# Cross-attention outputs stored whole and loaded back by head and column, and the maxima turned on VectorE

**Profiler page.** How to read it: one execution, slowest core, us unless ns; L and a number is a source line. 1 busy time by engine, 2 the same in 40 slices (tenths; PEclk the granted TensorE clock), 3 DMA queues, 4 the chain that set the end, 5 groups by cost and what they waited for, 6 DMA issues and landing times.

```text
span 665.8 us, 17025 instructions
## 1 busy us (share of the span) xinstructions
PE 622.6 (94%) x6822; PEld 268.1 (40%) x6822; DVE 549.0 (82%) x652; ACT 547.2 (82%) x1092; POOL 277.9 (42%) x490
## 2 busy tenths in 40 slices
PE   6966998999999999999999999999999999999998
PEld 4744552333333333333333333333333333333487
DVE  6973776999999999999999999999999999974041
ACT  5744667999999999999999999999999999996453
POOL 3033533584257426642754284438342722270100
PEclk9997997999999999999999999999999999998899
DMA  8997992555454253426243624362525242000001
GB/s 297 327 314 268 290 331 103 102 112 140 127 132 99 52 132 94 101 51 169 57 104 63 168 62 105 62 172 52 113 55 125 52 101 51 3 2 2 1 25 42
DMA packets 47354, 77.52 MB, mean 116 GB/s; under 512 B 9871, under 2 KB 32439, under 8 KB 47274
## 3 DMA queue, kind: packets, MB, share of 16 engines
q1 hardware_dynamic: 45140, 71.27, 40.5%
q10 hardware_dynamic: 2134, 5.14, 2.3%
HBM read 49.54 MB, written 26.53 MB: 114 GB/s over the span
## 4 chain that ended last, share of the span: by engine, by line
PE 62%; DVE 18%; ACT 8%; DMA 5%; issue 4%; SPq 1%; POOL 0%; ACTq 0%; POOLq 0%; DVEq 0%
PE ps L1358 24%; DVE mx_part L1035 16%; PE ps L1340 13%; PE ps L1292 12%; ACT pt L892 7%; PE ps L1198 2%; PE ps L1206 2%; PE ps L1398 2%; PE ps L1411 2%; DMA k_scr<-pt 1%; DMA b_pj<-in_L_ffn_b_proj 1%; PE ps L1189 1%; PE ps L1317 1%; SPq L436 1%; DMA mx_scr<-mx_bf 1%
## 5 line engine op out<-in xcount | busy, mean ns | idle before, releaser
L1035 DVE TENSOR_REDUCE mx_part<-ps 128x2 f32<-128x800 f32 (+1 forms) x512 | 482.2, 987 | 53.7 <-PE ps L1292 43.2
L892 ACT ACTIVATE pt<-ps 128x512 f32<-128x512 f32 (+1 forms) x832 | 451.9, 596 | 54.4 <-PE ps L1340 41.1
L1358 PE MATMUL ps<-pt,v_op 128*32 128x256 f32 (+1 forms) x3328 | 269.9, 396 | 7.8 <-issue 7.8
L1292 PE MATMUL ps<-k_op,q_ops 54*128 54x400 bf16 (+1 forms) x1024 | 174.5, 338 | 0.0
L1340 PE MATMUL ps<-q_ops,k_op 54*128 54x256 bf16 (+1 forms) x1664 | 164.4, 276 | 6.4 <-ACT pt L892 1.8
L1358 PEld LDWEIGHTS ps<-pt,v_op 128*32 128x32 f32 (+1 forms) x3328 | 66.7, 108 | 102.3 <-ACT pt L892 52.6
L1340 PEld LDWEIGHTS ps<-q_ops,k_op 54*128 54x128 bf16 (+1 forms) x1664 | 57.1, 96 | 104.0 <-ACT pt L892 82.3
L1292 PEld LDWEIGHTS ps<-k_op,q_ops 54*128 54x128 bf16 x1024 | 49.5, 93 | 121.5 <-issue 60.6
L637 POOL CAST mx_bf<-mx_t 8x128 bf16<-8x128 f32 x32 | 9.0, 282 | 184.5 <-ACT mx_t L858 173.3
L659 POOL TENSOR_TENSOR o_inv<-work,one_neg 128x8 f32<-128x8 f32 x32 | 52.8, 1649 | 21.1 <-ACT work L873 18.5
L1198 PE MATMUL ps<-work,w_qkv 128*128 128x512 f32 (+1 forms) x64 | 29.9, 550 | 4.2 <-ACT pt L788 3.6
(11 more groups left out here) (164 smaller groups left out, 442.8 us busy)
## 6 DMA issues: line engine op xcount, KB each, us to landing
k_scr<-k_pool SPq DMA_DIRECT2D x24, 400.2 KB, 5.6
k_op<-k_scr SPq DMA_DIRECT2D x64, 150.1 KB
k_op<-k_scr SPq DMA_DIRECT2D x64, 100.1 KB
v_scr<-v_op SPq DMA_DIRECT2D x8, 768.0 KB
q_ops<-q_scr SPq DMA_DIRECT2D x128, 48.0 KB
v_in<-v_scr SPq DMA_DIRECT2D x8, 768.0 KB
k_pool<-k_scr SPq DMA_DIRECT2D x7, 800.5 KB, 7.6
work<-in_ctx ACTq DMA_DIRECT2D x6, 768.0 KB
```

Source lines behind the costliest of these rows:

```text
L892: act.activation(pt[0:r, slot, hb * BANK:(hb + 1) * BANK], bank(step_bank(g, t, hb))[0:r, :], ACT.Exp).then_inc(exp_done, 1)
L1035: nc.vector.tensor_reduce(mx_part[:, g % 2, :, pr, qt, n], ps[:, 2 * (c % 2):2 * (c % 2) + 2, 0:hi - lo], AX.X, ALU.max).then_inc(s1_done, 1)
L1292: m = nc.tensor.matmul(outs[hb], q1_op[half(hb, 0, KR), slot, pr, qt * P:(qt + 1) * P], kv_k[half(hb, 0, KR), slot, pr, lo:hi], start=(arm ...
L1358: m = nc.tensor.matmul(bank(PV_BANK)[32 * h:32 * h + 32, 0:S], v_op[0:r, g, t, h, :], pt[0:r, (KT * g + t) % 4, (h % 2) * BANK + (h // 2) ...
```

**Old kernel.**

- median of 3 runs: 663.78 us (660.85 to 668.55)
- profiled execution, time and span: 667.78 us, 665.8 us
- TensorE busy (share of span): 622.6 us (94%)
- VectorE busy: 549.0 us (82%)
- ScalarE busy: 547.2 us (82%)
- GpSimd busy: 277.9 us (42%)
- DMA: 77.52 MB, mean 116 GB/s
- chain that ended last: PE 62%, DVE 18%, ACT 8%, DMA 5%, issue 4%

**Computes.**

```python
B, S, D, KEYS, NH, HD = 8, 256, 128, 1601, 16, 8     # F = 512, LoRA rank 16, 8-bit fake quantisation

def block(x, ctx, mask, g_xattn, g_ffn, ...):
    q = split_heads(layernorm(x) @ Wq + bq)           # [8, 16, 256, 8]
    k, v = split_heads(ctx @ Wk + bk), split_heads(ctx @ Wv + bv)   # [8, 16, 1601, 8]
    attn = softmax(q @ k.T / sqrt(HD) + mask)
    x = x + tanh(g_xattn) * (join_heads(attn @ v) @ Wo + bo)
    h = gelu(qat_lora_linear(layernorm(x), W_fc, b_fc, A_fc, B_fc))
    return x + tanh(g_ffn) * qat_lora_linear(h, W_proj, b_proj, A_proj, B_proj)

def qat_lora_linear(x, W, b, A, B):
    scale = max(abs(W)) / 127
    return x @ (clip(round(W / scale), -128, 127) * scale).T + b + 2 * (x @ A.T) @ B.T
```

**Change tried.** The output of each unit goes whole from o_raw to a DRAM scratch. Once a batch it comes back by eight loads, one for each head column d: numerators in one tile, denominators in another, with partition = 16 d + head. For that v_op holds eight columns of ones instead of one, so that the denominator stands in eight rows, and the output projection's weights are loaded once in the same order of rows. VectorE takes the reciprocal of the denominators at the start of the third unit of the next batch, GpSimd multiplies, and the projection stands in that unit's ninth step. No output passes through TensorE transposes any more. The maxima are turned by a VectorE transpose of 32x32 blocks behind the first chunk of the next unit, with mx_t now 128x32, and stored by four DMAs instead of one. The last batch's outputs are loaded, divided by VectorE and projected behind the third batch of the feed forward.

```diff
-    MX_STEP, O_STEP, OT_STEP, Y_STEP = 3, 4, 8, 11
+    INV_STEP, Y_STEP = 0, 8
     PREPARE = 9
...
             ORDER += [("s", g_, t_ + 2, 0), ("s", g_, t_ + 2, 1)]
-            if t_ == MX_STEP:
-                ORDER.append(("m", g_))
-            if t_ == O_STEP:
-                ORDER.append(("o", g_))
-            if g_ == 0 and t_ == OT_STEP:
-                ORDER.append(("b",))
-            if g_ == 0 and t_ == Y_STEP:
+            if g_ == 2 and t_ == Y_STEP:
                 ORDER.append(("y",))
...
         half_neg = sb("half_neg", [P, B * QT], fp32)
-        one_neg = sb("one_neg", [P, QT, HG], fp32)
         ln_sum = sb("ln_sum", [P, B * QT], fp32)
...
         mx_part = sb("mx_part", [P, 2, 2, PR, QT, RANGES], fp32)
-        mx_neg = sb("mx_neg", [P, 2, HG * QT], fp32)
-        mx_t = sb("mx_t", [HG * QT, 2, P], fp32)
-        mx_bf = sb("mx_bf", [HG * QT, 2, PARTS, P], bf16)
+        mx_neg = sb("mx_neg", [P, 2, 32], fp32)
+        mx_t = sb("mx_t", [P, 2, 32], fp32)
+        mx_bf = sb("mx_bf", [P, 2, PARTS, 32], bf16)
         q_first = sb("q_first", [P, 2, PARTS, BANK], bf16)
...
         w0 = 0
-        oT = work[:, w0:w0 + S]
+
+        od = sb("od", [P, 2, S], fp32)
+        o_num, o_den = od[:, 0, :], od[:, 1, :]
+        w_o2 = work[:, w0:w0 + D]
         w0 = w0 + S
...
         o_raw = work[:, o_rest:o_rest + 2 * S].rearrange("p (b s) -> p b s", b=2)
-        o_q = work[:, o_rest + 2 * S:o_rest + 2 * S + QT * D].rearrange("p (t d) -> p t d", t=QT)
+        oT = work[:, o_rest + 2 * S:o_rest + 3 * S]
         blT_pj = sb("blT_pj", [RANK, D], fp32)
-        o_inv = sb("o_inv", [P, QT, HG], fp32)
         inv_s = sb("inv_s", [P, 4], fp32)
...
         m0_scr = nc.dram_tensor("m0_scr", [PARTS, KEYS], bf16, kind="Internal").ap()
+        o_scr = nc.dram_tensor("o_scr", [2, G, P, S], fp32, kind="Internal").ap()
         v_scr = nc.dram_tensor("v_scr", [B, P, KT, D], fp32, kind="Internal").ap()
...
                 sp.wait_ge(mx_split, 4 * (u + 1))
-                sp.dma_start(mx_scr[par], mx_bf[:, par, :, :]).then_inc(mx_stored, 16)
-                sp.wait_ge(mx_stored, 16 * (u + 1))
+                for a in range(P // 32):
+                    sp.dma_start(mx_scr[par, :, :, 32 * a:32 * a + 32], mx_bf[32 * a:32 * a + HG * QT, par, :, :]).then_inc(mx_stored, 16)
+                sp.wait_ge(mx_stored, 64 * (u + 1))
                 for hb in range(2):
...
+            def store_o(u):
+
+                sp.wait_ge(o_done, u + 1 + 4)
+                if u % G == 0 and u >= 2 * G:
+                    sp.wait_ge(od_loaded, 16 * HD * (u // G - 1))
+                sp.dma_start(o_scr[u // G % 2, u % G], o_raw[:, u % 2, :]).then_inc(o_stored[u % 2], 16)
+
+            def load_o(n_):
+
+                for p in range(2):
+                    sp.wait_ge(o_stored[p], 16 * G // 2 * n_)
+                sp.wait_ge(oT_ready, n_)
+                heads = o_scr[(n_ - 1) % 2].rearrange("g (h n r) s -> (g h) n r s", h=HG, n=4)
+                for d in range(HD):
+                    sp.dma_start(od[NH * d:NH * (d + 1), :, :], heads[:, 0:2, d, :]).then_inc(od_loaded, 16)
+
+            def load_wo():
+
+                for d in range(HD):
+                    sp.dma_start(w_o2[NH * d:NH * (d + 1), :],
+                                 io["L0_xattn_Wo"].rearrange("(h d) n -> d h n", d=HD)[d]).then_inc(wo2_loaded, 16)
+
             for u in range(G * B):
...
                         load_v(i)
-                    sp.wait_ge(o_done, G * i + g + 1)
+                    store_o(u - 1)
                     if g == 0:
...
                     load_unit(i, g)
+                elif u:
+                    store_o(u - 1)
                 if u + 1 < G * B:
                     load_max(u + 1)
+                if u > G and u % G == 1:
+                    load_o(u // G)
                 if u == 0:
...
                     store_q(u + 1)
+                if u == 1:
+                    load_wo()
                 if u == 3:
...
+            store_o(G * B - 1)
+            load_o(B)
+
             def store_out(b, p):
...
             nc.gpsimd.memset(half_neg[:, :], -0.5)
-            nc.gpsimd.memset(one_neg[:, :, :], -1.0)
             link(nc.gpsimd.memset(ones_m[:, :], 0.0))
...
             nc.gpsimd.memset(x_all[:, 0:QT, :], 0.0).then_inc(work_set, 1)
-            nc.gpsimd.memset(work[:, o_rest:o_rest + 2 * S + QT * D], 1.0).then_inc(work_set, 1)
+            nc.gpsimd.memset(oT, 1.0).then_inc(oT_ready, 1)
...
                 link(nc.gpsimd.memset(v_op[:, lo:hi, :, :, :], 0.0))
-                link(nc.gpsimd.memset(v_op[:, lo:hi, :, :, HD:HD + 1], 1.0))
+                link(nc.gpsimd.memset(v_op[:, lo:hi, :, :, HD:2 * HD], 1.0))
...
-            def normalise(u, slot):
-
-                turned = o_t.rearrange("p (t j r) -> p t j r", t=QT, j=HG)
-                pool.wait_ge(o_ev, u + 1)
-                link(nc.gpsimd.tensor_tensor(o_inv[:, :, :], turned[:, :, :, HD], one_neg[:, :, :], ALU.pow))
-                if slot == 0:
-                    pool.wait_ge(oT_ps, u // G + 1)
-                nc.gpsimd.tensor_tensor(o_q[:, :, HG * HD * slot:HG * HD * (slot + 1)].rearrange("p t (j d) -> p t j d", j=HG),
-                                        turned[:, :, :, 0:HD], o_inv[:, :, :].unsqueeze(3).to_broadcast([P, QT, HG, HD]),
-                                        ALU.mult).then_inc(o_norm, 1)
+            def normalise(n_):
+
+                pool.wait_ge(o_inv_ready, n_)
+                pool.wait_ge(y_ps, n_)
+                nc.gpsimd.tensor_tensor(oT, o_num, o_den, ALU.mult).then_inc(oT_ready, 1)
...
                 u = G * i + g
-                if g == 1:
+                if g == 3:
                     add_y(i)
...
                     split_max(u + 1, (g + 1) % 2)
-                normalise(u, (g - 1) % G)
+                if g == 2 and i:
+                    normalise(i)
                 if not (last and g == G - 1):
...
                     spread_v(i + (g + 1) // G, (g + 1) % G)
-                if g == 1:
+                if g == 3:
                     center(i)
...
-                if n == MX_AT:
-                    act.wait_ge(mxT_ps, 1)
-                    act.activation(mx_t[:, 0, :], bank(7)[0:HG * QT, 0:P], ACT.Copy).then_inc(mx_ev, 1)
                 if n == MX_AT + 1:
                     act.wait_ge(mx_split, 4)
-                    act.dma_start(mx_scr[0], mx_bf[:, 0, :, :]).then_inc(mx_stored, 16)
+                    for a in range(P // 32):
+                        act.dma_start(mx_scr[0, :, :, 32 * a:32 * a + 32], mx_bf[32 * a:32 * a + HG * QT, 0, :, :]).then_inc(mx_stored, 16)
                 if n == MX_AT + 3:
-                    act.wait_ge(mx_stored, 16)
+                    act.wait_ge(mx_stored, 64)
                     for hb in range(2):
...
-            def take_max(u, bank_):
-                act.wait_ge(mxT_ps, u + 1)
+            def take_o(u, par):
+
+                act.wait_ge(pv_done, KT * (u + 1) + 4)
                 if u > 1:
-                    act.wait_ge(mx_split, 4 * (u - 1))
-                act.activation(mx_t[:, u % 2, :], bank(bank_)[0:HG * QT, 0:P], ACT.Copy).then_inc(mx_ev, 1)
-
-            def take_o(u, par):
-
-                act.wait_ge(pv_done, KT * (u + 1) + 4)
+                    act.wait_ge(o_stored[par], 16 * (u // 2))
                 act.activation(o_raw[:, par, :], bank(PV_BANK)[:, 0:S], ACT.Copy).then_inc(o_done, 1)
-
-            def take_turned(i, g, bank_):
-
-
-                u = G * i + g
-                act.wait_ge(o_turned, u + 1)
-                act.wait_ge(o_norm, u + 1)
-                if g == 1:
-                    act.wait_ge(mid_ready, i + 1)
-                act.activation(o_t, bank(bank_)[:, 0:S], ACT.Copy).then_inc(o_ev, 1)
-
-            def take_oT(n_, bank_):
-                act.wait_ge(oT_ps, n_ + 1)
-                act.activation(oT, bank(bank_)[:, 0:S], ACT.Copy).then_inc(oT_ready, 1)
...
                 act.wait_ge(y_ps, n_ + 1)
-                act.wait_ge(o_norm, G * n_ + 2)
+                if not isinstance(n_, int) or n_:
+                    act.wait_ge(mid_ready, n_)
                 act.activation(o_t, bank(bank_)[:, 0:QT * D], ACT.Copy, scale=tgates[:, 0:1]).then_inc(y_ev, 1)
...
                         take_o(G * i + g - 1, (g - 1) % 2)
-                    if t == O_STEP + LOOK:
-                        take_turned(i, g, ring_bank(("o", g)))
-                    if g == 0 and t == OT_STEP + LOOK:
-                        take_oT(i, ring_bank(("b",)))
-                    if g == 1 and t == Y_STEP + LOOK - KT:
+                    if g == 2 and t == Y_STEP + LOOK:
                         take_y(i, ring_bank(("y",)))
-                    if t == MX_STEP + LOOK and not (last and g == G - 1):
-                        take_max(G * i + g + 1, ring_bank(("m", g)))
...
+            def turn_max(u):
+
+                dve.wait_ge(mx_ready, u + 1)
+                if u > 1:
```

(156 more changed lines are left out.)

**Estimate beforehand.** The prediction took three nearly full engines as the bound, with VectorE becoming the floor. From 663.8 us it took 15 us for 31 shorter units and 2 us at the end, giving 647 us, range 638 to 660.

**After the run.** The edit hardly moved the run time (+0.49%).

The change made nothing faster: median 666.16 us (660.33 to 677.10, 20 runs) against 662.09 us (659.59 to 668.55, 20 runs), a ratio of 1.0049 with a 95% interval of 1.0027 to 1.0071: half a per cent slower. The ratio leaves out two executions of the kernel after, of 672.33 and 677.10 us, that ran in a slower state. The predicted 647 us and its range of 638 to 660 both missed. The two profiled executions have the same span, 665.8 us, so the traces show how gains and losses cancel; the one of the kernel before took 667.78 us, near the upper end of its runs, so the half per cent itself is not to be looked for in them.

A forecast was written before the change was run, and what follows sets the result against it.

The forecast's parts named there:

- TensorE is relieved: In each attention unit, TensorE was to lose about 0.85 us of work, falling from 15.45 to 14.6 us.
- VectorE becomes the floor: In attention, VectorE rises from 14.96 to 15.3 us a unit, period 15.5 to 15.6; 15 us saved in 31 units.
- a unit's two turns of outputs: In each attention unit, removing TensorE's two turns of outputs was to save 2 x 0.30 us of its work.
- The reciprocal at 0.1 to 0.2 us a unit: In attention, VectorE's new 128x256 reciprocal, once per batch, was estimated to add 0.1 to 0.2 us per unit.
- The way back of the maxima: In each unit: VectorE's transpose adds 0.2 us, TensorE's 0.27 us turn goes; nothing in the sum for the stores.
- The rival: In attention, late output loads or maxima stores stall everything: 4 us a batch, 675 us; slower by over 1%, chance 0.06.
- The end of the kernel: After attention, last outputs' turn goes and memory round trip hides behind feed-forward matmuls: 2 to 3 us less.
- Both waits named: At the kernel's end, TensorE's 0.51 us wait at the last outputs' turn and 1.24 us before the fourth batch's widening disappear.

**Why the prediction was wrong.**

The main cause: the maxima now leave by four narrow stores instead of one, and they reach TensorE too late once a batch. The saving itself was there. The attention runs in units of one batch and four heads, four units a batch. Four units in a row that no stall touches take 62.52 us instead of 64.50, and over the 29 units measured that is worth 16.2 us; but 22.0 us of new stalls ate it (the lower clock behind them included), 12.6 of them in the second unit of each batch, where TensorE stands still for the maxima. With only one of the four stores issued the kernel took 653.80 us, a ratio of 0.9839 (0.9785 to 0.9892) against the kernel before, where the change as it stands has 1.0049 (1.0027 to 1.0071); no other single edit gave more. With VectorE's reciprocal cut to one column and GpSimd's key split moved behind the maxima as well, it took 644.49 us, ratio 0.9721 (0.9651 to 0.9791). The outputs' round trip through memory was in both.

Point by point:

- **TensorE is relieved, VectorE becomes the floor, and a unit takes 15.5 to 15.6 us, 0.5 less: right in its total, by errors that offset each other.** The undisturbed units take 15.63 us on average (62.52 / 4) instead of 16.12, and VectorE is busy for 15.31 of them, where 15.3 was forecast. But TensorE fell to 15.0 us, not to 14.6: the forecast took 0.30 us, the duration of one, for each of a unit's two turns of outputs, while 34 of them had kept the engine busy for 7.5 us, 0.22 each, since they overlap. Its load fell by 0.56 us a unit, not by 0.85. The reciprocal cost more than forecast, and the units without it came out shorter: 15.07 us, with VectorE busy 14.86 and TensorE 14.82, level with each other. Only in the third unit, with the reciprocal, does VectorE stand clearly above (16.65 against 15.55). So VectorE as the floor is shown for that unit alone, and that the mean unit was hit is in part luck.
- **The reciprocal at 0.1 to 0.2 us a unit: mis-sized by a factor of two to four.** That is 0.4 to 0.8 us a batch; a reciprocal of 128x256 took 1.75 us, 0.44 a unit. No row of the kernel before had one of more than a few columns; the low end of the forecast is what a copy of that shape took there (0.42 us). It is paid nearly in full: without it the third unit of a batch in which nothing else came late fell from 17.31 to 15.77 us, by 1.54, and there are six such units among the 29. The Trainium skill, page "VectorE: DVE Perf Modes", section "First, the fixed hardware budget", says that the reciprocal runs as iterative-divide operations with a repeat count of 8; the trace agrees in kind, with 1.75 us beside 0.42 us for the product of the same 128x256 shape (L1062).
- **The way back of the maxima was taken as free: this step failed.** The prediction priced the transpose (0.2 us, as measured) and the removed turn, but put what lies between at nothing in its sum. One store cost SyncE 0.28 us of issue, four cost 2.8 to 2.9 us in most units. This delays the maxima themselves, and it delays the key store that SyncE issues next; the keys of a later batch come late, and GpSimd, in program order, waits for them (to 456.87 in the batch shown) with finished maxima behind it (ready at 454.67). The stores are not all of this: the shorter unit before it alone brings the deadline 1.89 us nearer. TensorE then stood still for up to 3.1 us. Putting the key split behind the maxima took 7.7 us off the 29 units; leaving out three of the four stores took 13.1, and three of five second units were still 1.1 to 1.7 us late.
- **The rival was named, but at 0.06.** The prediction's way to a slower kernel had two halves, late loads of the outputs or late narrow stores of the maxima, at 4 us a batch. The first did not happen: VectorE waited 1.5 us in all for those loads, although SyncE spends 3.6 to 4.6 us issuing them a batch. The second did, and the 22.0 us of stalls are about 3 us a batch. The trace of before already bore on it: GpSimd there waited 9.84 us for a key load, and the next maxima came only 0.58 us after it was free. Three stores more at the 0.28 us of the one would have been 0.84 us, an estimate from rows of the kernel before, and already more than this slack. That they would cost 2.5 us more could not be read there.
- **Not in the sum at all: TensorE's clock.** After 2.58 us of idle time the granted clock stood at 0.50, the 1.2 GHz level, for 3 us of the unit shown. Third units with a clock of 0.91 took 19.05 us and those at 1.00 took 17.72, in one and the same kernel (the one that sends the outputs through memory but turns and stores the maxima as before): 1.33 us more. The Trainium skill, page "TensorE: Matmul & The Clock Gate", section "What's actually happening", says that the clock is throttled by default and that activity releases it; the trace agrees, the clock being 1.00 in every calm unit and 0.50 behind the wait shown. A wait does not always bring the fall: those two kinds of third unit had the same waits, of 1.2 and 0.6 us, and a second unit of the kernel after that was 1.8 us late (251.63 to 268.53) kept its clock of 1.00.
- **The end of the kernel: right in mechanism, a little high in size.** 2 to 3 us were forecast. Both waits named are gone, and from the last copy of the outputs to the end it takes 32.0 us instead of 33.7, 1.7 less. The two units before that gained 1.2 us more, but 0.9 of it in a unit whose clock was 0.86 instead of 0.80; that clock lay between 0.75 and 0.86 in the runs, so this part is not shown to be the change's.

Do the costs add? The reciprocal alone cut to one column took 5.2 us off the 29 units instead of six times 1.54, because the units between then ran ahead into later maxima: TensorE waited 13.6 us for them instead of 11.1. The three edits one by one took 5.2, 7.7 and 13.1 us, 26.0 together, and all at once 25.4; each figure is from one execution. Either part of the change by itself was close to nothing. The outputs through memory alone had a ratio of 0.9981 (0.9945 to 1.0017): its undisturbed four units take 64.2 us instead of 64.5, since the reciprocal takes what the turns give. The maxima turned on VectorE and stored by four alone had 0.9960 (0.9920 to 0.9999): its undisturbed four units take 63.0 us, but key loads came late there too, with second units of up to 19.19 us.

Open: why one narrow store takes 0.65 to 0.72 us to issue. The store of before wrote one contiguous block, the new ones write 24 runs of 64 bytes each; the number of runs as the cause was argued and not isolated. What decides whether the clock falls behind a wait is open too. The 2.1 to 3.6 us that the first of the 29 units loses in every variant with VectorE's transpose and the outputs' round trip was not followed up either: TensorE waits there for query operands.

**What to carry to other kernels.**

When a unit is bound by several engines at once, a relief of one shows only if every small round trip inside the unit keeps its deadline: list, for each DMA that is waited for, who issues it, what stands before it in that queue, and how many tenths of a microsecond it has to spare in the trace. A shorter unit brings every such deadline nearer by itself. Count a DMA by its issues and their form, not by its bytes: one store turned into four cost the queue ten times as much here. Take an engine's relief from the busy time of a group, not from the duration of one instruction times the count. An operation never seen at its new width on an engine that is nearly full should get a wide range, and where new waits on TensorE are possible, the sum needs a term for the clock that may fall behind them.

**What the runs showed of the hardware.**

- Issue time on SyncE's queue differed with the form of the transfer: 0.28 us for a 6 KB store into one contiguous block, mostly 0.65 to 0.72 us for a 1.5 KB store in 64-byte runs, 3.6 to 4.6 us for eight loads of 32 KB in 1 KB runs. A quarter of the bytes in more runs took more than twice the issue time.
- VectorE's reciprocal of 128x256 took 1748 ns, about four times the 0.42 us of a product of that shape; the transpose of 128x32 took 201 ns.
- In the unit shown the half clock began about 1.9 us after TensorE had taken up work again, not during its wait: 1.00 at 464 to 465 with no matmul at all, 0.50 from 467 on. The same waits of 1.2 and 0.6 us were followed by a fall in one unit and by none in another.
